# Layer statistics from sums and squared deviations, one-step weight residues and another order of the rows, in a four-layer graph network on eight cores

**Profiler page.** How to read it: one execution, slowest core, us unless ns; L and a number is a source line. 1 busy time by engine, 2 the same in 40 slices (tenths; PEclk the granted TensorE clock), 3 DMA queues, 4 the chain that set the end, 5 groups by cost and what they waited for, 6 DMA issues and landing times.

```text
span 320.0 us, 5678 instructions; the slowest of 8 cores (310.3 to 320.0 us)
## 1 busy us (share of the span) xinstructions
PE 272.5 (85%) x2076; PEld 181.7 (57%) x2076; DVE 249.0 (78%) x612; ACT 154.1 (48%) x311; POOL 147.7 (46%) x193
## 2 busy tenths in 40 slices
PE   0369999999999969999997999782897997899980
PEld 0247777777767749998655555221445473466430
DVE  0898899899999402995998878998789658657984
ACT  2575776766766642102642754433532444222263
POOL 2467777877757945701903497712050112000521
PEclk9979999999999996999997999996799998999996
DMA  6978646546444040006000000000000000000033
GB/s 155 342 226 308 227 134 203 193 142 219 165 133 133 0 131 3 3 8 256 2 2 3 0 2 0 0 2 0 1 0 3 0 2 0 0 2 0 3 121 141
DMA packets 7580, 26.13 MB, mean 82 GB/s; under 512 B 896, under 2 KB 1024, under 8 KB 5632
## 3 DMA queue, kind: packets, MB, share of 16 engines
q1 hardware_dynamic: 7552, 25.76, 24.2%
HBM read 23.66 MB, written 2.10 MB: 80 GB/s over the span
## 4 chain that ended last, share of the span: by engine, by line
PE 51%; DVE 32%; ACT 7%; DMA 5%; issue 3%; POOL 1%; SPq 0%; DVEq 0%; ACTq 0%
PE bank L489 9%; PE bank L481 7%; PE bank L491 5%; PE bank L468 5%; PE bank L494 5%; PE bank L470 5%; PE bank L469 5%; PE bank L492 4%; DVE ss L1211 4%; DVE arena L1627 3%; DMA o_sb<-x_turned 3%; DVE stats L1562 3%; DMA y_f<-W_O_turned 2%; DVE ws_hi L1305 2%; DVE arena L1240 2%
## 5 line engine op out<-in xcount | busy, mean ns | idle before, releaser
L489 PE MATMUL bank<-arena 128*128 128x512 f16 (+3 forms) x256 | 72.1, 307 | 3.5 <-DVE arena L1240 3.5
L491 PE MATMUL bank<-arena 128*128 128x384 f16 (+1 forms) x192 | 53.9, 281 | 0.0
L494 PE MATMUL bank<-arena 128*128 128x384 f16 (+1 forms) x192 | 53.8, 280 | 0.0
L481 PE MATMUL bank<-ident,y_f 128*128 128x128 f32 x256 | 40.2, 283 | 13.4 <-POOL y_f L1908 13.4
L492 PE MATMUL bank<-arena 128*128 128x128 f16 x256 | 50.8, 224 | 0.0
L897 ACT ACTIVATE arena<-bank 128x512 f16<-128x512 f32 x64 | 37.7, 593 | 25.6 <-PE bank L481 25.5
L1211 DVE TENSOR_REDUCE ss<-t_sb 128x8 f32<-128x1024 f32 x32 | 38.7, 1214 | 14.0 <-ACT t_sb L886 14.0
L1240 DVE TENSOR_TENSOR arena<-bank,arena 128x512 f16<-128x512 f32 x64 | 42.4, 680 | 5.0 <-ACT arena L897 5.0
L481 PEld LDWEIGHTS bank<-ident,y_f 128*128 128x128 f32 x256 | 31.3, 147 | 14.2 <-issue 13.4
L468 PE MATMUL bank<-arena 128*128 128x512 f16 (+1 forms) x100 | 31.9, 335 | 2.2 <-DVE arena L1619 0.9
L492 PEld LDWEIGHTS bank<-arena 128*128 128x128 f16 x256 | 25.7, 101 | 13.3 <-issue 0.4
(11 more groups left out here) (274 smaller groups left out, 674.7 us busy)
## 6 DMA issues: line engine op xcount, KB each, us to landing
o_sb<-x_turned SPq DMA_DIRECT2D x3, 1024.0 KB, 9.6
t<-x_turned SPq DMA_DIRECT2D x3, 1024.0 KB, 6.2
wg_both<-x_turned SPq DMA_DIRECT2D x3, 1024.0 KB, 5.6
wl_both<-x_turned SPq DMA_DIRECT2D x3, 1024.0 KB, 6.1
h_sb<-x_turned SPq DMA_DIRECT2D x3, 1024.0 KB, 5.6
arena<-x_own SPq DMA_DIRECT2D x2, 1024.0 KB, 6.4
h_sb<-x_turned SPq DMA_DIRECT2D x2, 512.0 KB, 6.8
o_sb<-L_gnn_W_grav SPq DMA_DIRECT2D x1, 1024.0 KB, 5.9
```

The source lines that it names most:

```text
L481: last = eng.transpose(XT_BANK[n % len(XT_BANK)][:, c], xn_f[:, b, c], ident[:, :])
L489: last = eng.matmul(S_BANK[t][:, r], hi[:, c], hi[:, r], start=first, stop=False)
L491: eng.matmul(S_BANK[t][:, off], hi[:, c], lo[:, off], start=False, stop=False)
L494: last = eng.matmul(S_BANK[t][:, off], lo[:, c], hi[:, off], start=False, stop=False)
```

**Starting point.**

| | before |
|---|---|
| median of 3 runs | 319.29 us (319.19 to 352.71) |
| profiled execution, slowest core | 320.0 us span |
| cores of that execution | 310.3 to 320.0 us |
| mean granted TensorE clock, slowest and fastest core | 0.943, 0.975 |
| busy: TensorE matmul | 272.5 us (85%) |
| busy: VectorE | 249.0 us (78%) |
| busy: ScalarE | 154.1 us (48%) |
| busy: GpSimd | 147.7 us (46%) |
| chain that ended last, by engine | TensorE 51%, VectorE 32%, ScalarE 7%, DMA 5% |

**Task.**

```python
# x: (64, 128, 512), adj: (128, 128)
def _layernorm(x, axis=-1, eps=1e-05):
    m = jnp.mean(x, axis=axis, keepdims=True)
    v = jnp.var(x, axis=axis, keepdims=True)
    return (x - m) / jnp.sqrt(v + eps)
...
out = jnp.einsum('bnf,nm->bmf', x, support * kernel) + bias      # layers 1 and 2: both are adj
...
x = _layernorm(x + _L0_gnn_ref(x, adj, L0_gnn_bias), axis=-1)
x = _layernorm(x + _L1_gnn_ref(x, adj, adj, L1_gnn_bias), axis=-1)
x = _layernorm(x + _L2_gnn_ref(x, adj, adj, L2_gnn_bias), axis=-1)
x = _layernorm(x + _L3_gnn_ref(x, adj, L3_gnn_W_lang, L3_gnn_W_grav, L3_gnn_W_V, L3_gnn_W_O,
                               L3_gnn_gate_logit, L3_gnn_log_sigma), axis=-1)
```

**Patch.** The additions of all stages also write each row's sum (accum_out). VectorE makes the negative mean of two rows at a time from it (means). ScalarE subtracts it, squares, and accumulates the squares into dev_sum (deviations), which before it did for the last stage of group 1 alone; bn_stats and bn_aggr go. The scaled weights' low halves are made by one instruction per row, without the f32 product ws_f. VectorE makes the high halves of two of the four rows in stage B (sum_high). In the order of the rows, group 1's stage B mix moves on TensorE ahead of turn_h of group 0, and with it group 1's layer 0 normalisation moves ahead of h on VectorE and ScalarE. The core of the diff:

```diff
+        high_on_dve = lambda stage, g, b: stage == "B" and b >= G // 2
...
             shift(2, 0)
             for b in ROWS:
                 mix(2, 0, b)
+            shift(1, 1)
+            for b in ROWS:
+                mix(1, 1, b)
             eng.wait_ge(prod_used, 3 * T)
             turn_h(0, 0)
             turn_h(0, 1)
...
             turn_h(0, 3)
-            shift(1, 1)
-            for b in ROWS:
-                mix(1, 1, b)
             yt(GRAV, 0, 2)
...
+            def deviations(stage, g, b):
+
+                eng.wait_ge(mean_done, mean_at(stage, g, b) + 1)
+                n = "ABCK".index(stage)
+                eng.activation(x_in[g][:, b, :], t_sb[g][:, b, :], ACT.Square, bias=neg_mean[:, g, n, b:b + 1], scale=1.0,
+                               accum_out=dev_sum[:, g, n, b:b + 1]).then_inc(dev_done, 1)
...
             sum_split(0, 0, 0)
             sum_split(0, 0, 1)
+            deviations("A", 0, 0)
+            deviations("A", 0, 1)
             xw_split(1, 0)
             sum_split(0, 0, 2)
             xw_split(1, 1)
+            deviations("A", 0, 2)
+            deviations("A", 0, 3)
             sum_split(0, 0, 3)
             xw_split(1, 2)
             root_of("ln0", 0)
@@ -1134,35 +1154,55 @@
             xw_split(1, 3)
             sum_split(0, 1, 0)
             sum_split(0, 1, 1)
-            for b in ROWS:
-                sum_split(1, 0, b)
+            deviations("A", 1, 0)
+            deviations("A", 1, 1)
+            sum_split(1, 0, 0)
+            sum_split(1, 0, 1)
+            deviations("B", 0, 0)
+            deviations("B", 0, 1)
+            deviations("B", 0, 2)
+            deviations("B", 0, 3)
             root_of("ln1", 0)
             weights_split(2, 0)
             sum_split(0, 1, 2)
             sum_split(0, 1, 3)
+            deviations("A", 1, 2)
+            deviations("A", 1, 3)
+            deviations("C", 0, 0)
+            deviations("C", 0, 1)
+            root_of("ln0", 1)
+            deviations("C", 0, 2)
+            deviations("C", 0, 3)
+            weights_split(1, 1)
             root_of("ln2", 0)
+            sum_split(1, 1, 0)
             h_rows(0)
-            root_of("ln0", 1)
+            sum_split(1, 1, 1)
+            deviations("B", 1, 0)
+            deviations("B", 1, 1)
             ht_split(0, 0)
...
                                              scalar=1.0 / (XW_SCALE * AN_SCALE), in1=x_in[g][:, b, :],
-                                             op0=ALU.mult, op1=ALU.add).then_inc(mix_used, 1)
+                                             op0=ALU.mult, op1=ALU.add,
+                                             accum_out=t_sum[:, g, layer, b:b + 1]).then_inc(mix_used, 1)
...
+            def sum_high(layer, g, b):
+                eng.wait_ge(mix_used, mix_at("ABCK"[layer], g, b) + 1)
+                eng.tensor_copy(t_hi[g][:, b, :], t_sb[g][:, b, :]).then_inc(thi_dve, 1)
...
-            def measure(layer, g, b):
-                eng.wait_ge(mix_used, mix_at("ABCK"[layer], g, b) + 1)
-                eng.bn_stats(stats[:, g, layer, b, :], t_sb[g][:, b, :]).then_inc(stat_done, 1)
-                measured[0] += 1
+            def means(stage, g, some):
+                n = "ABCK".index(stage)
+                eng.wait_ge(mix_used, mix_at(stage, g, some.stop - 1) + 1)
+                eng.tensor_scalar(neg_mean[:, g, n, some], t_sum[:, g, n, some], -1.0 / N, None,
+                                  ALU.mult).then_inc(mean_done, 1)
 
             def two_sums(layer, g, b):
                 add_up(layer, g, b)
                 add_up(layer, g, b + 1)
-                measure(layer, g, b)
-                measure(layer, g, b + 1)
+                means("ABCK"[layer], g, slice(b, b + 2))
...
-            def variance(layer, g):
-
-                eng.wait_ge(stat_done, measured[0])
-                eng.memset(held[:, 0:1], 0.0)
-                for b in ROWS:
-                    ins = eng.bn_aggr(mv[:, g, layer, b, :], stats[:, g, layer, b, :])
-                link(ins)
-
+            def variance(layer, g, some=slice(0, G)):
+
+                eng.wait_ge(dev_done, dev_at("ABCK"[layer], g, some.stop - 1) + 1)
                 eps = LN_EPS * (1.0, W1_SCALE ** 2, W1_SCALE ** 4, 1.0)[layer]
-                eng.tensor_scalar(half_var[:, g, layer, :], mv[:, g, layer, :, 1], eps, -0.5, ALU.add,
-                                  ALU.mult).then_inc(var_ready, 1)
-
-            def shift_of(layer, g):
-
-                return eng.scalar_tensor_tensor(out=nmr[:, g, layer, :], in0=mv[:, g, layer, :, 0], scalar=-1.0,
-                                                in1=rstd[:, g, layer, :], op0=ALU.mult, op1=ALU.mult)
+                eng.tensor_scalar(half_var[:, g, layer, some], dev_sum[:, g, layer, some], -0.5 / N, -0.5 * eps, ALU.mult,
+                                  ALU.add).then_inc(var_ready, 1)
+
+            def shift_of(layer, g, some=slice(0, G)):
+
+                return eng.tensor_tensor(nmr[:, g, layer, some], neg_mean[:, g, layer, some], rstd[:, g, layer, some],
+                                         ALU.mult)
...
-                halves = [slice(0, G // 2), slice(G // 2, G)]
                 s = adj_at(layer + 1, g)
-                for n, half in enumerate(halves):
-                    eng.tensor_tensor(ws_f[:, half, :], bcast_mid(w1_of[layer][:, :], G // 2),
-                                      bcast_last(rstd[:, g, layer, half], P), ALU.mult).then_inc(wf_done, 1)
-                    if n == 0:
-                        shift_of(layer, g).then_inc(shift_ready, 1)
-                for n, half in enumerate(halves):
-                    eng.wait_ge(wf_done, 2 * s + n + 1)
-                    eng.wait_ge(whi_done, G * s + half.stop)
-                    eng.tensor_tensor(ws_lo[:, g, half, :], ws_f[:, half, :], ws_hi[:, g, half, :],
-                                      ALU.subtract).then_inc(wlo_done, 1)
+                shift_of(layer, g).then_inc(shift_ready, 1)
+                for b in ROWS:
+                    eng.wait_ge(whi_done, G * s + b + 1)
+                    eng.scalar_tensor_tensor(out=ws_lo[:, g, b, :], in0=w1_of[layer][:, :], scalar=rstd[:, g, layer, b:b + 1],
+                                             in1=ws_hi[:, g, b, :], op0=ALU.mult, op1=ALU.subtract).then_inc(wlo_done, 1)
...
             add_up(0, 0, 1)
+            means("A", 0, HALF(0))
             xw_rest(0, 3)
-            measure(0, 0, 1)
             add_up(0, 0, 2)
             xw_rest(1, 0)
-            measure(0, 0, 2)
             add_up(0, 0, 3)
-            measure(0, 0, 3)
+            means("A", 0, HALF(2))
             xw_rest(1, 1)
+            sum_rest(0, 0, 3)
             variance(0, 0)
-            sum_rest(0, 0, 3)
             xw_rest(1, 2)
             norm_weights(0, 0)
             xw_rest(1, 3)
-            add_up(0, 1, 0)
-            add_up(0, 1, 1)
+            two_sums(0, 1, 0)
             take_shift(1, 0)
-            add_up(1, 0, 0)
-            add_up(1, 0, 1)
-            measure(1, 0, 0)
-            add_up(1, 0, 2)
-            measure(1, 0, 1)
-            add_up(1, 0, 3)
-            measure(1, 0, 2)
-            measure(1, 0, 3)
-            variance(1, 0)
+            two_sums(1, 0, 0)
+            two_sums(1, 0, 2)
+            sum_high(1, 0, 2)
+            sum_high(1, 0, 3)
             sum_rest(1, 0, 3)
             add_up(0, 1, 2)
+            variance(1, 0)
+            add_up(0, 1, 3)
+            means("A", 1, HALF(2))
             norm_weights(1, 0)
-            add_up(0, 1, 3)
             take_shift(2, 0)
-            add_up(2, 0, 0)
-            add_up(2, 0, 1)
-            measure(2, 0, 0)
-            add_up(2, 0, 2)
-            add_up(2, 0, 3)
-            for b in range(1, G):
-                measure(2, 0, b)
+            two_sums(2, 0, 0)
+            variance(0, 1)
+            two_sums(2, 0, 2)
+            sum_rest(0, 1, 3)
+            norm_weights(0, 1)
             variance(2, 0)
-            measure(0, 1, 0)
+            take_shift(1, 1)
+            two_sums(1, 1, 0)
             norm(2, 0)
-            for b in range(1, G):
-                measure(0, 1, b)
-            variance(0, 1)
-            sum_rest(0, 1, 3)
+            two_sums(1, 1, 2)
+            sum_high(1, 1, 2)
+            sum_high(1, 1, 3)
             ht_rest(0, 0)
             ht_rest(0, 1)
...
             last_sum(0, 1)
-            measure(3, 0, 0)
+            means("K", 0, HALF(0))
             yt_rest(LANG, 1, 3)
             last_sum(0, 2)
             distances(1)
-            measure(3, 0, 1)
-            measure(3, 0, 2)
+            last_sum(0, 3)
+            means("K", 0, HALF(2))
             norms_of_lang(1)
             whole_gram(1)
             refine_lang(1)
             gravity_degrees(1)
             scale_lang(1)
             lang_kernel(1)
-            last_sum(0, 3)
             u_rest(1, 0)
-            measure(3, 0, 3)
+            u_rest(1, 1)
             variance(3, 0)
```

(150 more changed lines are left out.)

**After the run.** Change in run time: +2.5%.

| | before | after |
|---|---|---|
| median | 319.96 us (4 runs, 319.19 to 352.71) | 326.91 us (4 runs, 326.27 to 328.71) |
| ratio of the times | 1 | 1.0249, 95% interval 1.0196 to 1.0302 |
| profiled execution, spans of the cores | 310.3 to 320.0 us | 319.9 to 324.5 us |
| busy: VectorE, ScalarE | 249.0, 154.1 us | 238.7, 170.3 us |
| chain that ended last | TensorE 51%, VectorE 32%, ScalarE 7% | TensorE 55%, VectorE 27%, ScalarE 8% |

The account below looks back on a forecast made before the run. VectorE was taken to set the pace where the change acts. Gains of 3 us (earlier h), 2.5 us (mixes), 0.5 us (clock) and 0.5 us (end) sum to 6.5 us, less half a microsecond for waits: 313.3 us, range 308 to 319.5 us.

Parts of the forecast that it names:

- 3 us of earlier h: Group 0's h: credited 3 us earlier, not 5, as ScalarE becomes nearly full and each variance waits for it.
- The 5 us: VectorE ahead of group 0's h: about 5 us less work, after work leaving and work coming in.
- the sixteen bn_stats counted: VectorE between 184 and 222 us: 16 bn_stats, 10.6 us, leave it.
- The in-order waits: Engine queues: half a microsecond taken off the summed gain for in-order waits.
- The 7 us that come in ahead of h: VectorE: some 7 us come in, group 1's layer 0 normalisation, scaled weights, two stage B additions, two high halves, means.
- TensorE's 2.5 us for group 1's stage B mixes: TensorE's gap before group 0's h: 12 mixes, about 2.5 us, fill part, no longer standing between layer 3's products.
- The clock: TensorE matmuls behind the gap: fewer run at the low clock (granted at 0.63 and 0.73), worth 0.5 us.
- Behind 232 us TensorE was called nearly full: TensorE behind 232 us: nearly full, so it gives nothing more.
- The 0.5 us at the end: End of the kernel: group 0's last statistics leave VectorE, worth 0.5 us.
- the sums are nearly free: VectorE additions: 684 ns with accumulation against 680 ns without.
- the 11.4 us counted: ScalarE between 184 and 222 us: gets 16 squares of 714 ns, 11.4 us, and becomes nearly full.
- The way to the other side: ScalarE stands at squares with late means: h 3 us later, gap stays, 322 us; slower by over 2% given 0.10.

**Why the prediction was wrong.**

The main cause of the slowdown is the new order of the rows. With the whole change but the order the kernel takes 321.12 us, with the order 326.91 us; with the order alone, on the old statistics, it takes 336.36 us against 319.17 us. Most of it lies in one stretch, in which work of group 1 was set ahead of group 0's h and of its gravity low halves: with that stretch alone put back, the time is 322.99 us. The rest of the change doesn't repay it: without the order it costs 0.4% (interval 0.1 to 0.8%).

- **"3 us of earlier h" was the step that failed.** h came 6.0 us later (40.0 against 34.0 us after the first addition of stage A). The step took VectorE's work that leaves, less the work that comes in ahead of h, 5 us, as time, and took 2 us off for the waits for ScalarE. The 5 us were not there: VectorE is busy for 29.9 us up to h in place of 30.8 us. Three of the sixteen bn_stats counted stand behind h in the kernel before, and the thirteen ahead of it are 8.0 us of its busy time, while the means came to 3.0 us and two low halves beside GpSimd to 3.2 us in place of 1.2 us. Nor did less work bring h forward: with the whole change but the order VectorE's busy time up to h fell by 4.8 us, and h came 0.8 us later. The squares take the place of bn_stats in the chain: mean, two squares of 0.71 us, half variance. From last addition to h's root it is then 3.1 us in place of 3.5 us, and the stages ahead gave that up again: the root of stage B came 0.6 us later (25.4 against 24.8 us). The in-order waits, for which half a microsecond was taken off, are what the time went into.
- **The 7 us that come in ahead of h** were counted as busy time of one queue. They are a chain of three engines: the root, ScalarE's high halves, VectorE's low halves, TensorE's shift, then two additions. On the slowest core VectorE waits in it (0.62 us for ws_hi) while group 0's finished squares wait behind it. From the last addition to the root h now needs 5.6 us there and 6.7 us in the median of the cores, in place of 3.5 us. In stage B, where a low half and two additions were set ahead of steps of the root, it is 6.3 us in place of 3.9 us.
- **TensorE's 2.5 us for group 1's stage B mixes** were thought to fill the gap for nothing. They fill it, but h moved behind them, and the following stretch became emptier: between the two h, TensorE idles 8.3 us against 5.0 us before. Up to the norms of lang of group 0, by which TensorE has started 401 matmuls in both kernels, it idles 16.8 us against 12.8 us: nothing was filled in all.
- **The clock** was to give 0.5 us. It falls in two to four separate stretches of a core where before each core had one up to there: length times missing clock went from 4.3 to 6.8 us in the median of the cores.
- **Behind 232 us TensorE was called nearly full**, with nothing to lose there. That was so before (7.87 us of matmuls in the 8 us from there on); after, it had 5.3 us. Two places moved on VectorE cost 1.6 us by h of group 1 and another 1.9 us by its norms of lang: the shift ahead of two ready low halves, and a stage K addition and its mean ahead of the norms. With both put back the kernel took 325.33 us, and its end came 1.0 us sooner.
- **The 0.5 us at the end** came out near in size, by luck. From group 1's norms of lang to the end it is 18.6 us in place of 19.4 us. The cause given was that group 0's last statistics leave VectorE, but with the new order alone, bn_stats kept, it is 18.8 us, and with the new statistics in the old order 20.6 us. What the end gained is work that the new order set ahead of the norms, where it was paid for: 56 matmuls are left behind them in place of 63.
- **Right:** the sums are nearly free (0.685 us per addition against 0.680 us), a square costs 0.71 us, and ScalarE's busy time up to h rose by about the 11.4 us counted, to 26.5 from 14.6 us. It was expected to be nearly full; it was busy for 26.5 of 40.0 us.
- **The way to the other side** named squares that wait for late means and priced h at 3 us later and 322 us. The runs point elsewhere: the statistics alone cost 1.9 us (321.26 us against 319.41 us), and of h's 6.0 us of delay 0.8 us are left without the new order of the rows. Both together are 7 us.

The Trainium skill, in "Perfetto Trace Analysis", section "Optimizing Scalar/DVE Operations", says that offloading work to ScalarE may make sense where VectorE is saturated. This case agrees under the new order alone: there the move is worth 10 us (336.86 to 326.91 us), under the old order it is worth nothing. How busy VectorE was doesn't tell the two apart: up to h it was 39.1 of 44.6 us under the new order and 30.8 of 34.0 us under the old one.

Two things stay open. TensorE's mixes ahead of the turn of h and VectorE's queue ahead of h were only put back together, so their shares are not told apart. And the one-step low halves and VectorE's high halves were not run each by itself; together they bring h forward by 1.0 us (34.8 for 35.8 us) and change nothing in the time that can be measured (321.12 and 321.26 us).

**What to carry to other kernels.**

An in-order queue is priced by what stands behind a wait, not by its busy time: before a row of a later group is set ahead of the critical row, write down which engines its own chain goes through, and how long the critical row, once ready, would stand behind it. For moving work to an idle engine, price the difference in latency from last input to result: here 4.8 us less work on VectorE shortened the step from addition to root by 0.4 us. A relief and a new order should be timed apart: here one costs 0.4 to 0.7% and the other 5.8 us or 17 us, depending on whether the first is there.

**What the runs showed of the hardware.**

A tiny VectorE instruction can wait for a whole GpSimd instruction. Over the kernel after, VectorE's view by tile:

```profile
L1611 DVE TENSOR_SCALAR neg_mean<-t_sum x18: 144/170/1191, 186.6 to 317.4; 128x2 f32<-128x2 f32 x14, 128x1 f32<-128x1 f32 x4
```

The three durations are least, median and most, in ns. The long one is the mean at 299.38 us, which ended at 300.57, as GpSimd's tensor_tensor ended at 300.54. Another took 1.06 us, from 205.57 us, and ended at 206.63, as GpSimd's ended at 206.61. A low half of 128x512 took VectorE 1.53 us from 207.33 us, beside one of GpSimd's, and 0.69 us from 217.16 us, where GpSimd stood idle. The Trainium skill, in "SBUF — State Buffer", section "Who interferes with whom", says that tensor_scalar can enter a two-port mode that needs the port pair shared with GpSimd, and that one then fully blocks the other; the trace agrees, with 1.19 us in place of 0.17 us.

An accumulated result shows up as an instruction of its own: 0.08 us on VectorE behind an addition, and on ScalarE 187 ns behind a square. Neither stretches the queue by its length: VectorE's additions of stage B still start 0.67 us apart (202.36 and 203.03), against 0.66 us before, and ScalarE's squares 0.71 us apart (202.23 and 202.94).
